# Gated delta attention with FFN on one core: K, V, O and first states handed between engines, first build reordered

## What was changed

- `FILL`: K takes the place ahead of T1 (the turned q of batch 1). On TensorE K is turned before T1, and ScalarE keeps K (`keep_k`) right after the Gram matrix.
- The copy of V out of PSUM (`keep_v`), and in chunk 0 of a group those of O and of the state, go from VectorE to ScalarE, to the end of ScalarE's list of the step. The factor 0.5 of V goes into the norm.
- In chunk 0 of groups 1 to 3 the gate projection of batch 0 comes ahead of the last join (`join_h(2)`), not after delta.
- First build: V is turned after 3 finished tiles of taps and not 6; q2 and q3 have banks of their own, which `claim` now knows; the gate's first part comes ahead of `sum_decays`; k, v and q0 of step 1 are projected before `turn_h(0)`; q0 of step 0 waits until K is kept; ScalarE does tap 0 of k and v of step 1 in the first build.
- Step 0: the exponentials of its own rows (`exp_rows(0, 0, 1)`) come ahead of tap 0 of q0; VectorE does `join_w(0)` ahead of the six taps of k and v.

```diff
-FILL = ["k", "v", "q0", "T0", "G", "T1", "K", "q1", ...
+FILL = ["k", "v", "q0", "T0", "G", "K", "T1", "q1", ...
@@ TensorE
-                    if FILL[k] in kinds(was_chain, was_build):
+                    own = was_chain is None and was_build == 0 and FILL[k] in ("q2", "q3")
+                    if FILL[k] in kinds(was_chain, was_build) and not own:
...
+                if chain is None and tile == "q0":
+                    ktok_done.wait(pe, 0, 1)
...
                     if chain is None and tile == "V":
-                        taps_done.wait(pe, build, 6)
-                    bank = claim(tile, chain, build)
+                        taps_done.wait(pe, build, 3)
+                    first_k = chain is None and tile == "K"
+                    bank = fill[FILL.index(tile) % 3] if first_k else claim(tile, chain, build)
...
-                if run:
-                    turn_q(1)
                 if build is not None and keeps_state(build):
                     turn_kv("K", 0, k_turned)
+                if run:
+                    turn_q(1)
...
                     for b in range(B):
                         broadcast_rows(b)
+                    coef_done.wait(pe, 0, 1)
+                    project_gate_high(0, 0)
+                    taps_done.wait(pe, 0, TILES - 1)
+                    project_gate_high(0, 1)
                     sum_decays()
-                    project_gate(0, 0)
-                    taps_done.wait(pe, 0, TILES - 1)
-                    project_gate(0, 1)
+                    project_gate_low(0, 0)
+                    project_gate_low(0, 1)
...
+                    if early_gate(chain):          # chunk 0, not step 0
+                        open_bank_and_project(0)   # claim g0, then the whole gate projection
                     join_h(2)
...
-                if nxt is not None and chain == 0:
+                if nxt is not None and chain is None:
                     project("q0", nxt, build)
                 if build is not None:
                     turn_h(0, build)
-                if nxt is not None and chain != 0:
+                if nxt is not None and run:
                     project("q0", nxt, build)
@@ ScalarE
+            def keep_v(step):
+                sk_done.wait(act, step, 1)
+                v_turned.wait(act, step, 1)
+                for b in range(B):
+                    last = fn(v_tok[step % 2][:, b], fill[FILL.index("V") % 3][:, b * P:(b + 1) * P], ACT.Copy,
+                              scale=kk[:, 3, b:b + 1])
+                last.then_inc(v_done.sem, 1)
... first build, after the two gate tanh
+                keep_v(0)
+                tap0("k", 1)
+                tap0("v", 1)
... each step
-                if build is not None:
+                if build is not None and build > 1:
                     tap0("k", build)
                     tap0("v", build)
...
+                if chain == 0:
+                    exp_rows(0, 0, 1)
                 if build is not None:
                     tap0("q0", build)
...
                     keep_gram(build)
+                if build is not None and keeps_state(build):
+                    keep_k(build)
                 if run:
                     copy_hn(1)
                     square_q(1)
...
                     tap0("q1", build)
-                if build is not None and keeps_state(build):
-                    keep_k(build)
                 if build is not None:
                     tap0("q2", build)
...
-                if chain == 0:
-                    exp_rows(0, 0, 1)
...
-                if build is not None:
+                if run and build is not None:
                     exp_rows(build, 1)
+                if run and not stateful(chain):
+                    for b in range(B):
+                        supd_ready.wait(act, chain, b + 1)
+                        fn(state[:, b], bankY[b][:], ACT.Copy).then_inc(s_done.sem, 1)
+                    for b in range(B):
+                        pd_ready.wait(act, chain, b + 1)
+                        og_done.wait(act, last_step, b + 1)
+                        fn(O[:, b], bankH[b][:].rearrange("p (h t) -> p h t", h=GRP), ACT.Copy).then_inc(o_done.sem, 1)
+                if run and build is not None:
+                    keep_v(build)
@@ VectorE
                 taken = [0]
+                if chain == 0:
+                    join_w(0)
                 if build is not None:
                     taps(6)
-                if run:
+                if run and chain:
                     join_w(0)
...
-                if build is not None:
-                    keep_v()
-                if run:
+                if run and stateful(chain):
...
-                            nc.vector.tensor_copy(O[:, b], pd).then_inc(o_done.sem, 1)
...
-                            nc.vector.tensor_copy(state[:, b], bankY[b][:]).then_inc(s_done.sem, 1)
```

More of the change, by code:

```diff
@@ L59 @@
 MASKED = -1e30
-FILL = ["k", "v", "q0", "T0", "G", "T1", "K", "q1", "q2", "q3", "QK0", "QK1", "KS0", "KS1", "O0", "g0", "g1", "V"]
+FILL = ["k", "v", "q0", "T0", "G", "K", "T1", "q1", "q2", "q3", "QK0", "QK1", "KS0", "KS1", "O0", "g0", "g1", "V"]
 BUILD = {"k", "v", "q0", "q1", "q2", "q3", "G", "K", "V"}
@@ L511, in project, with project_gate_high @@
                 last.then_inc(proj_ready.sem, 1)
-            def project_gate(step, b):
+            def project_gate_high(step, b):
                 c, bank = chunk(step), gate_bank(step, b)
@@ L519, in project_gate, with project_gate_low @@
                     mm(bank[:], lhsT=x, rhs=w, start=n == 0, stop=False)
+            def project_gate_low(step, b):
+                c, bank = chunk(step), gate_bank(step, b)
                 wg_lo_done.wait(pe, group(step), 1)
@@ L660, in broadcast_rows, with early_gate, open_bank_and_project @@
                         .then_inc(spread_ready.sem, 1)
+                def early_gate(step):
+                    return step > 0 and not stateful(step)
+                def open_bank_and_project(b):
+                    claim(f"g{b}", chain, build)
+                    project_gate_high(chain, b)
+                    project_gate_low(chain, b)
                 def turn_kv(tile, i, signal):
                     if chain is None and tile == "V":
-                        taps_done.wait(pe, build, 6)
-                    bank = claim(tile, chain, build)
+                        taps_done.wait(pe, build, 3)
+                    first_k = chain is None and tile == "K"
+                    bank = fill[FILL.index(tile) % 3] if first_k else claim(tile, chain, build)
                     for b in range(B):
@@ L687, in emit @@
                     last.then_inc(gram_ready.sem, 1)
+                if build is not None and keeps_state(build):
+                    turn_kv("K", 0, k_turned)
                 if run:
                     turn_q(1)
-                if build is not None and keeps_state(build):
-                    turn_kv("K", 0, k_turned)
                 if run:
@@ L757, in emit @@
                         turn_x1(1)
-                    for b in range(B if chain else 0):
-                        claim(f"g{b}", chain, build)
-                        project_gate(chain, b)
+                    for b in range(1 if early_gate(chain) else 0, B if chain else 0):
+                        open_bank_and_project(b)
                     for b in range(B if keeps_state(chain) else 0):
@@ L901, in tap0 @@
                 if tile == "k":
-                    silu_done.wait(act, step - 1, 3)
+                    silu_done.wait(act, step - 1, 3 if step > 1 else 1)
+                elif tile == "q0" and step == 1:
+                    silu_done.wait(act, 0, 3)
                 view = conv_bank(tile, step)[:, 0:B * XW].rearrange("p (b t) -> p b t", b=B)
@@ L1331, in join_w @@
                             ts(flat(W2[HALF:])[:, i:B * GRP:2], y[HALF:, 0:B * P].rearrange("p (a m) -> p a m", m=HALF), -1.0, None, ALU.mult)                                .then_inc(w_done.sem, 1)
[L1333 to L1338, removed]
                 def substitute(first, end):
@@ L1391, in emit @@
                     kk_chain.wait(dve, build, 2)
-                    ts(kk[:, 1], kk[:, 0], EPS_K, None, ALU.add).then_inc(kk_chain.sem, 1)
+                    ts(kk[:, 1], kk[:, 0], 0.25, 0.25 * EPS_K, ALU.mult, ALU.add).then_inc(kk_chain.sem, 1)
                     kk_chain.wait(dve, build, 3)
@@ L1408, in emit @@
                         dve.wait_ge(su["beta"], 1)
-                    stt(out=bp[:], in0=beta[:, bc * TC:(bc + 1) * TC].rearrange("p (b h) -> p b h", b=B)[:, :, bj * GRP:(bj + 1) * GRP], scalar=-1.0,
+                    stt(out=bp[:], in0=beta[:, bc * TC:(bc + 1) * TC].rearrange("p (b h) -> p b h", b=B)[:, :, bj * GRP:(bj + 1) * GRP], scalar=-0.25,
                         in1=kk[:, 2].unsqueeze(2).broadcast_to([P, B, GRP]), op0=ALU.mult, op1=ALU.mult).then_inc(bp_done.sem, 1)
@@ L1472, in emit @@
                         pd = bankH[b][:].rearrange("p (h t) -> p h t", h=GRP)
```

(6 more changed lines are left out.)

## The program it belongs to

```python
qkv = _causal_dwconv_silu(x @ qkv_w.T, conv_w)
q, k, v = jnp.split(qkv, [H * DK, H * DK + HKV * DK], axis=-1)    # k, v repeated for 4 query heads each
q = _l2norm(q) * DK ** (-0.5);  k = _l2norm(k)
alpha = jnp.exp(jax.nn.log_sigmoid(x @ gk_w.T) / 16);  beta = jax.nn.sigmoid(x @ b_w.T)
def step(S, inp):
    q_t, k_t, v_t, a_t, b_t = inp
    S = S * a_t
    delta = (v_t - k_t @ S) * b_t
    S = S + outer(k_t, delta)
    return S, q_t @ S
o = rms_norm(o) * out_norm_w * silu(x @ g_w.T)
x = layernorm(x + o @ o_w.T)
x = layernorm(x + (silu(x @ w_gate.T) * (x @ w_up.T)) @ w_down.T)
```

## The kernel as it stood

| what | value |
|---|---|
| median of 3 runs | 619.73 us (619.51 to 621.94) |
| the profiled execution's own time | 619.47 us |
| its span | 617.7 us |
| PE busy | 571.0 us (92%) |
| DVE busy | 528.4 us (86%) |
| ACT busy | 444.9 us (72%) |
| POOL (GpSimd) busy | 317.4 us (51%) |

### One profiled run, no edit

The page is one execution under the profiler, slowest core; times in us unless marked ns, Lnnn a source line. Parts: engine busy times, 40 slices in busy tenths (PEclk is TensorE's granted clock), DMA queues, the critical chain, the costliest instruction groups (busy, mean ns, idle before and its releaser), DMA issues.

```text
span 617.7 us, 15587 instructions
## 1 busy us (share of the span) xinstructions
PE 571.0 (92%) x5073; PEld 474.5 (77%) x5073; DVE 528.4 (86%) x2034; ACT 444.9 (72%) x1529; POOL 317.4 (51%) x411
## 2 busy tenths in 40 slices
PE   5767799999989999999899999998999998998995
PEld 5656678787968787879687878796878775998995
DVE  3988979999989998999899989998999988546554
ACT  4537578897777888977778889777788797552331
POOL 3537363757383637573836375738363725243332
PEclk9778889999999999999999999999999999999998
DMA  7432011012111110112111101010101050000000
GB/s 237 149 51 73 4 41 36 7 36 59 36 42 36 42 36 9 34 61 35 42 35 42 36 8 36 9 36 8 36 8 36 10 205 2 1 1 18 3 18 34
DMA packets 15536, 25.43 MB, mean 41 GB/s; under 512 B 4704, under 2 KB 9184, under 8 KB 15072
## 3 DMA queue, kind: packets, MB, share of 16 engines
q1 hardware_dynamic: 15456, 24.44, 14.0%
HBM read 21.75 MB, written 1.11 MB: 37 GB/s over the span
## 4 chain that ended last, share of the span: by engine, by line
PE 56%; DVE 33%; ACT 4%; issue 4%; POOL 1%; DMA 0%; SPq 0%; POOLq 0%; DVEq 0%
PE bank L510 9%; DVE zprod L1346 7%; PE bank L844 7%; DVE zsub L1350 5%; DVE conv L1308 5%; PE bank L541 5%; PE bank L723 4%; PE bank L860 3%; PE bank L659 2%; PE bank L730 2%; DVE R L1431 2%; PE bank L753 2%; PE bank L519 2%; ACT bank L1051 2%; PE bank L650 2%
## 5 line engine op out<-in xcount | busy, mean ns | idle before, releaser
L1308 DVE SCALAR_TENSOR_TENSOR conv<-bank,w_conv,conv 128x256 f32<-128x256 f32 x288 | 125.4, 479 | 15.2 <-ACT conv L904 13.2
L1701 POOL TENSOR_TENSOR HF<-zsub,cst 128x256 f32<-128x256 f32 x32 | 21.6, 695 | 146.8 <-DVE zsub L1350 146.8
L1346 DVE TENSOR_TENSOR zprod<-sub,zsub 128x20 f32<-128x20 f32 (+15 forms) x512 | 85.0, 208 | 0.0
L1350 DVE TENSOR_REDUCE zsub<-zprod 128x4 f32<-128x20 f32 (+15 forms) x512 | 74.8, 188 | 0.0
L510 PE MATMUL bank<-xb_hi,w_hi 128*128 128x262 f32 x192 | 64.8, 337 | 6.2 <-ACT bank L1051 3.7
L904 ACT ACTIVATE conv<-bank,w_conv 128x256 f32<-128x256 f32 x96 | 45.0, 468 | 34.2 <-PE bank L510 32.6
L541 PE MATMUL bank<-wo,OT 128*128 128x256 f32 x256 | 61.6, 385 | 0.0
L1631 POOL TENSOR_TENSOR sub<-coef 128x256 f32<-128x256 f32 (+1 forms) x64 | 58.0, 924 | 0.0
L1672 POOL TENSOR_TENSOR HT<-HF,DT 128x512 f32<-128x512 f32 x32 | 43.3, 1373 | 26.6 <-ACT HF L1042 23.6
L510 PE MATMUL bank<-xb_lo,w_hi 128*128 128x262 f32 x192 | 56.8, 296 | 0.0
L510 PE MATMUL bank<-xb_hi,w_lo 128*128 128x262 f32 x192 | 56.6, 295 | 0.0
(11 more groups left out here) (180 smaller groups left out, 1795.8 us busy)
## 6 DMA issues: line engine op xcount, KB each, us to landing
DT<-cum_rows SPq DMA_DIRECT2D x16, 512.0 KB, 4.8
w_raw<-wqkvT SPq DMA_DIRECT2D x3, 768.0 KB, 4.6
wg_raw<-wgT SPq DMA_DIRECT2D x4, 512.0 KB, 4.1
wo<-owT SPq DMA_DIRECT2D x4, 512.0 KB, 4.0
gx<-gram SPq DMA_DIRECT2D x16, 64.0 KB, 2.1
x_res<-xtok SPq DMA_DIRECT2D x2, 512.0 KB, 6.0
ff_all<-wgateT SPq DMA_DIRECT2D x1, 1024.0 KB, 4.7
ff_all<-wupT SPq DMA_DIRECT2D x1, 1024.0 KB, 6.8
```

The costliest lines, as they stand in the source:

```text
L1308: stt(out=conv[:, m], in0=view[:, :, HALO - i:XW - i], scalar=w_conv[:, bj * TILES + m, TAPS - 1 - i:TAPS - i], in1=conv[:, m], op0=ALU.mu ...
L1346: tt(out=zprod[:, b, :, 0:t + 1], in0=sub[:, b, :, t, 0:t + 1], in1=zsub[:, b, :, 0:t + 1], op=ALU.mult).then_inc(z_prod.sem, 1)
L1350: nc.vector.tensor_reduce(zsub[:, b, :, t + 1], zprod[:, b, :, 0:t + 1], AX.X, ALU.add)\
```

## Forecast, written ahead of the run

TensorE and VectorE were taken as nearly tied in the steady steps, TensorE's own work bounding. Terms 2 + 2 + 1.5 - 1 + 3.5 + 2 + 0.5 = 10.5 us, less 1 us, gave 610.0 us, range 603.5 to 616.5.

## Measured

| | before | after |
|---|---|---|
| median | 619.62 us (618.66 to 621.94) | 615.42 us (615.28 to 615.60) |
| span of the profiled execution | 617.7 us | 613.5 us |
| PE, DVE, ACT busy | 571.0, 528.4, 444.9 us | 576.6, 515.8, 460.9 us |

What follows compares the result with a forecast made beforehand.

Steps and rivals of the forecast that it cites:

- The steady steps: Steps from 235 to 515 us: 3.5 us from K, copied early, freeing a projection's bank sooner, and 2 us from VectorE's copies.
- VectorE's lost copies: Steady steps: VectorE loses 0.42 us of V in 15 steps, 2.4 us in three group starts; TensorE bounds it to 2 us.
- TensorE's 10 us of holes in 280 us: Steady steps, 235 to 515 us: TensorE busy 270.14 of 280 us, so only about 10 us of holes to win.
- The first build and step 0: Start of the kernel: gains of 2, 2 and 1.5 us, less about 1 us for q0's projection waiting for K.
- projections moved under the substitution: First build: projections of step 1, which stood behind V's turn at 36.76 us, go under the substitution; 2 us saved.
- exponentials moved off the chain of step 0: Step 0: the 1.56 us piece and one before it lay on the chain and move into slack; 2 us saved.
- the copies that leave VectorE at the end of step 0: VectorE's 0.42 us on V and four times 0.60 us on O and states go to ScalarE; 1.5 us saved.
- the new wait of q0's projection on K: First build: q0's projection waits for K, giving about 1 us back.
- The clock near the start: From 74 to 105 us, clock 0.88: a fuller start may raise the clock sooner; 0.5 us gained.
- copies that ScalarE reaches late: Deduction from the summed gains, no place named: 1 us lost because ScalarE comes late to copies.
- The strongest way to the other side: Most steps: ScalarE late to V, O and states delays next turn and q0 bank by 1 us; ends at 622 us.

## Looking back

### Why the prediction was right in direction and twice too large

The kernel became 4.2 us faster (619.62 to 615.42 us); the forecast was 9.6 us. Five points follow, with the main cause of the outcome first. A "substitution" is timed here by the GpSimd operation right behind it, and step 0 is the stretch from the end of the first substitution to the end of the second.

- **The steady steps, right.** The prediction gave 3.5 us to the projection of q2 no longer waiting for the squares of turned q, and 2 us to VectorE's lost copies, 5.5 us in all. Between the 3rd and the 16th substitution the changed kernel gained 5.2 us, and this is the main cause of the speedup. With K's new turn undone and all else kept, the wait of 5.6 us was back and 4.0 us of the gain from the 4th substitution on were lost; with the copies of V, O and states put back on VectorE 2.0 us were. The wait's row of the kernel before gave the right size. That TensorE's 10 us of holes in 280 us capped the rest, as the prediction had it, was not tested; 7 us of holes are left.

- **The first build and step 0, mis-sized: the step that failed.** The prediction took 2 us for projections moved under the substitution, 2 us for exponentials moved off the chain of step 0, 1.5 us for the copies that leave VectorE at the end of step 0, less 1 us for the new wait of q0's projection on K: a gain of 4.5 us. Measured, these four came to a loss of about 0.6 us.
  - The wait was given 1 us. The copy it waits for takes 0.36 us, but it stands in ScalarE's list behind two exponentials that wait for VectorE: K was turned at 15.87 us and the projection began at 18.36 us. The first substitution ended 2.7 us later than before. With K in another bank and without that wait it ended 2.2 us sooner again and the kernel took 612.58 us; of these 2.2 us, 1.0 us lasted to the last substitution.
  - Projections and exponentials were given 4 us. Both did move: V was turned at 32.58 us and not at 36.76 us, and the eight exponentials that ran from 50.88 us before now run from 40.53 us. Yet step 0 took 32.1 us and not 33.1 us, a gain of 1.0 us; without the wait on K it took 31.9 us. No run undid these two alone. From 40 to 50 us the changed kernel had half clock where the kernel before had 0.98, and how much of the missing 3 us that took stays open.
  - The copies were given 1.5 us. With V, O and states back on VectorE the step after step 0 took 30.6 us and not 29.5 us, so they were worth 1.1 us there.

- **The clock near the start, right sign, too small.** The prediction added 0.5 us for a clock that rises sooner. The kernel before had half clock, 0.50, from 71.2 to 81.4 us, with TensorE busy for 8.89 of those 10.2 us; the changed kernel had 1.00. That was worth about 2.9 us, an estimate (the step took 33.6 us before, the same step of later groups 30.7 us). The row with clock 0.88 for 74 to 105 us already showed the loss: all of it lay in one stretch of half clock, and TensorE was busy throughout. But the clock did not rise sooner: the changed kernel had 10.2 us of half clock from 39.8 us on, of which the kernel before had less than 1 us. That is where TensorE is less busy (6.84 of the 10 us from 40 us on). A second trace with the order of before (only work of the last step moved) has the stretch from 70.0 to 80.4 us, and two more of the changed order have none there; without the wait on K 3.4 us of it are back, with K's new turn undone 6.8 us. Why it moves, no run shows.

- **The last step, missing from the prediction.** It had 1 us for copies that ScalarE reaches late. In the last step ScalarE's list has V's copy (about 0.5 us) ahead of the FFN weights and of the turned H that TensorE waits for, and TensorE's hole there grew from 1.25 to 2.11 us. Behind it the clock fell to half twice: eight matmuls took 3.53 and not 1.99 us, four others 3.68 and not 1.99 us. The step grew from 33.7 to 37.1 us and gave back 3.4 of the 7.55 us won until then. Two runs show that 2.7 to 2.8 us of this are the clock, and not ScalarE's order. With TensorE's holes of that step filled with matmuls whose results nobody reads, the kernel with more work took 612.70 us and the step 34.4 us, at clock 1.00. With K's new turn undone, V's copy still on ScalarE and a hole of 2.10 us ahead of the same matmul, the clock stayed at 1.00 and the step took 34.3 us. The second run also shows that the wider hole alone does not bring the clock down; why it fell in the changed kernel stays open. Some 0.5 to 0.7 us are left for the hole and ScalarE's later start.

- **The strongest way to the other side**, ScalarE coming late to V and the states in most steps, did not happen: the changed kernel gained in the steady steps, with ScalarE's busy time up from 444.9 to 460.9 us. In the last step ScalarE did come late, but the cost there was nearly all the clock's.

In sum, with the forecast in brackets: +2.7 (first build; +1 for the wait) - 1.0 (step 0; -4 for projections and exponentials) - 1.1 (rest of the step after it; -1.5 for copies) - 2.9 (clock from 71 to 81 us; -0.5) - 5.2 (steady steps; -5.5) + 3.4 (last step; +1 for late copies) = -4.1 us, the measured 4.2 us within rounding. That the time still lay near the forecast is in part luck: the clock gave 2.4 us more near the start than it was sized at, for a reason that the prediction did not have.

The Trainium skill, page "TensorE: Matmul & The Clock Gate", section "HAM oscillation — how this bites in real kernels", describes TensorE falling back to half rate across its idle gaps, so that the burst behind a gap starts slow. By that rule the last step was at risk, and the trace of the changed kernel agrees: clock 0.80 from 498 to 515 us, and slow matmuls right behind a hole of 2.11 us. The kernel before kept 1.00 behind its hole of 1.25 us, and so did the kernel with K's new turn undone behind one of 2.10 us, so whether a hole costs anything showed only in a run.

### What to carry to other kernels

A wait on a small copy costs what stands ahead of that copy in its engine's list, not the copy; follow the list back before giving it a price. A bank order that lets a projection wait for an early, short copy in place of a late, long one is worth what the row of that wait says. Where TensorE is near full, look at every stretch whose clock is under 1.00 and at the holes that a change could widen or shift: the matmuls behind one may cost more than the hole, and cheap matmuls in the hole can give that back. Behind a hole of the same width the matmuls lost 3.2 us in one kernel here and nothing in another, so measure before giving it a price.

### What the runs showed of the hardware

- Added matmuls made the kernel faster: 1.88 us of products of constants in one hole and three smaller ones behind it took the last step from 37.1 to 34.4 us and the time from 615.42 to 612.70 us, with the clock in that stretch up from 0.80 to 1.00.
- At clock 0.50 a group of four 512-column f32 matmuls took 3.68 us, where it took 1.98 us at full clock. A single 262-column one of the projections is shown with 0.42 us in place of 0.28 us, which hides the loss: such matmuls overlap, and they started every 0.22 us in place of every 0.12 us. Compare the distance of starts, or whole groups.
- The width of a hole does not tell what the clock does behind it. In the last step of three kernels a hole of 2.1 us stood ahead of the same matmul: in the changed kernel two stretches of 3.4 us at half clock came behind it, with K of the first build in another bank one, with K's new turn undone none. In the changed kernel with one piece of ScalarE's work moved, a hole of 1.89 us, 4 us later, was followed by one stretch of 10.2 us, for nearly the same loss (last step 37.5 and 37.1 us). What decides it stays open; no run here isolated it.
- The clock's own record is not complete: for 0 to 37 us of the changed kernel it shows 0.91, with no half clock before 29.6 us, while the projections of the first build take 0.42 us each from 18.75 to 22.46 us. In the kernel before they take 0.42 us where the record says 0.50, and 0.28 us where it says 1.00. The Trainium skill, page "TensorE: Matmul & The Clock Gate", section "Seeing it yourself", warns that these events are unreliable and wants them cross-checked; here the length of a matmul was the better witness.
